# A fused attention and expert kernel: the key parts of batch 2 and later copied from SBUF straight into the score stack, through two buffers

## The chip, the cores and the metric

The kernel runs on one core of one Trainium2 chip. The metric is the device time of one execution in microseconds (us). Work is spread over TensorE (PE, with its weight loads as PEld), VectorE (DVE), ScalarE (ACT), GpSimd (POOL) and SyncE (SP), whose queue issues nearly all DMAs; the DMAs of that queue run on 16 DMA engines.

## The reference, cut to what matters

```
x = x + tanh(g_xattn) * xattn(layernorm(x), ctx, ctx)     # 16 batches, 112 queries, 375 keys, 16 heads of 16
x = x + tanh(g_ffn) * ffn(layernorm(x))                   # 8 experts, top-1 routing, and a shared expert

q, k, v = (query @ Wq.T, key @ Wk.T, value @ Wv.T) split into heads
attn = softmax(einsum('bhqd,bhkd->bhqk', q, k) * HEAD_DIM ** -0.5)
out = einsum('bhqk,bhkd->bhqd', attn, v) merged @ Wo.T + bo
```

## The kernel before

The first 315 us are the attention, batch by batch, software-pipelined by hand: the order of every engine's instructions is the order in which the code is written, and semaphores couple the engines. The rest is the router, the shared expert and 21 tiles of routed rows.

Scores are made from bf16 parts: each fp32 key is cut into three bf16 parts (part 0, 1, 2), each query too, and six products of parts are summed in one matmul, since the six pairs of parts are stacked on the contraction axis. `kst[p]` (keys, 96 rows = 6 pairs x 16 dimensions, plus two rows for the maximum) and `qst[p]` (queries) are that stack, one of each for even batches (p = 0) and odd ones (p = 1). The lists `K_PARTS` and `Q_PARTS` say which part stands in which 16 rows. The columns of a stack are 16 heads of 375 keys; heads 0 to 7 are the first half (`hh` or `o` = 0), heads 8 to 15 the second.

While batch b is worked on, the stack of batch b + 2 is made, in these steps for each half: `project_k` on PE gives the keys; `first_part` (ACT), `rest` (DVE), `second_part` (ACT) and `third_part` (POOL) cut them into `kp`, which lies as 128 partitions (16 dimensions x 8 heads) by 3 parts by 375 keys, and raise `k3_ok`. Then SP stores `kp` to a tensor in DRAM (`k_parts_dram`, `store_keys`), waits until that has landed (`k_out`) and loads it back as stack rows (`load_keys`: three DMAs of 48, 32 and 16 rows, 6000 bytes a row). The turn through DRAM moves the dimension to the partition axis. Queries of all batches are stored at the start (`store_queries`, six copies, one per pair) and loaded one batch and half at a time (`load_queries`, one DMA with 112 queries, 224 bytes, per piece). A half of the stack may be overwritten once batch b has read it, which `sc_done` says: after `scores(b, p, 0, 2)` for the first half, after `scores(b, p, 1, 2)` for the second. `kp` is one buffer for all batches.

PE takes batch b + 2 up one batch later: in `batch(b + 1)`, right behind the first `scores`, `max_scores` makes the scores of heads 0 and 1 of the batch after, waits for `k_in` and `q_in` of the first half, and goes on two heads at a time; heads 8 and 9 (second half) come behind `scores(b + 1, p, 1, 0)`. DVE takes the maximum of each head (`negmax`).

SP's queue runs in order, and a wait on it stops all DMAs behind it. In one batch of the loop it holds, in this order: both `store_keys`, the first half's `load_stack` (queries, then three key loads), the second half's, the context of batch b + 4, and then a pair of expert weights (even batches) or cleared rows (odd ones).

Batches 0 and 1 are the start: the queries of batch 0 go from SBUF to the stack directly by twelve small DMAs (`spread_first_queries`), and ACT's `q_first(3, o)`, which cuts the last group of queries, waits until the queries of group 1 have left the same buffer (`q_out`).

Of the kernel before, what the change touches and what calls it, by code (L numbers as in the profile page):

```python
# [34 lines left out]
NK = 375  # L35
# [14 lines left out]
K_PARTS = [0, 1, 2, 0, 1, 0]  # L50
Q_PARTS = [0, 0, 0, 1, 1, 2]
# [18 lines left out]
def build(nc, x, ctx, g_xattn, g_ffn, Wq, Wk, Wv, Wo, bo, ln_w, ln_b, router_w, gate_w, up_w, down_w,  # L70
          sh_gate, sh_up, sh_down, out):
    stack = ExitStack()
    with stack:
# [16 lines left out]
        k_dram = nc.dram_tensor("k_parts_dram", [B, 2, PARTS, HD, HH, NK], BF16).ap()  # L90
        q_dram = nc.dram_tensor("q_parts_dram", [2, NPAIR, HD, HH, T], BF16).ap()
# [51 lines left out]
        kp = sb("kp", [P, 2, PARTS, NK], BF16, scope=s1)  # L143
# [178 lines left out]
        def _(sp):  # L322
# [33 lines left out]
            def store_keys(b, o):  # L356
                sp.wait_ge(k3_ok, 2 * b + o + 1)
                sp.dma_start(k_dram[bass.ds(b, 1), o].rearrange("a t d e k -> (d e) (a t) k"), kp[:, o, :, :])\
                    .then_inc(k_out[o], 16)

            def load_keys(b, p, hh):
                sp.wait_ge(k_out[hh], 16 * b + 16)
                src = k_dram[bass.ds(b, 1), hh]
                row = 0
                for n in (3, 2, 1):
                    sp.dma_start(kst[p][row:row + n * HD, hh * HH * NK:(hh + 1) * HH * NK],  # L366
                                 src[:, 0:n].rearrange("a t d e k -> (a t d) (e k)")).then_inc(k_in[p][hh], 16)
                    row += n * HD

            def load_queries(b, p, hh):  # L370

                sp.dma_start(qst[p][0:ROWS, hh * HQ:(hh + 1) * HQ].rearrange("p (e q) -> p e q", q=S),
                             q_dram[hh, :, :, :, bass.ds(b * S, S)].rearrange("t d e q -> (t d) e q"))\
                    .then_inc(q_in[p][hh], 16)

            def load_stack(b, p, hh):
                sp.wait_ge(sc_done, 6 * b - 12 + 3 * hh + 3)
                load_queries(b, p, hh)
                load_keys(b, p, hh)

            def store_queries(g):

                for o in range(2):
                    sp.wait_ge(q3_ok, 2 * g + o + 1)
                    row = 0
                    for part, n in enumerate((3, 2, 1)):
                        sp.dma_start(q_dram[o, row:row + n, :, :, g * GT:(g + 1) * GT].rearrange("t d e q -> (d e) t q"),
                                     qp[g % 2][o][:, part:part + 1, :].broadcast_to([P, n, GT])).then_inc(q_out[g % 2][o], 16)
                        row += n
# [8 lines left out]
            for o in range(2):  # L398
                store_keys(0, o)
            load_ctx_after(2, 0)  # L400
            for o in range(2):
                load_keys(0, 0, o)
# [3 lines left out]
            for o in range(2):  # L406
                store_keys(1, o)
            load_ctx_after(3, 1)
            for o in range(2):
                load_keys(1, 1, o)  # L410
                sp.wait_ge(q_out[0][o], 16 * PARTS)
                load_queries(1, 1, o)
# [43 lines left out]
            for e in range(B // 2 - 3, E):  # L456
                expert(e)
# [30 lines left out]
        def _(pe):  # L488
# [101 lines left out]
            def max_scores(b, p, heads):  # L590

                for h in heads:
                    if h % HH == 0:
                        pe.wait_ge(k_in[p][h // HH], 24 * (b - p) + 48)
                        if isinstance(b, int) and b == 0:
                            pe.wait_ge(q_first_in[h // HH], 16 * NPAIR)
                        else:
                            pe.wait_ge(q_in[p][h // HH], 8 * (b - p) + 16 * p)
# [329 lines left out]
        def _(act):  # L928
# [27 lines left out]
            def second_part(b, o):  # L956
                act.wait_ge(kr_ok, 2 * b + o + 1)
                copy(kp[:, o, 1, :], kr[:, o, :]).then_inc(k2_ok, 1)
# [29 lines left out]
            for o in range(2):  # L988
                first_part(0, o)
            second_part(0, 0)  # L990
            put_weight(2, wqT[:, :, :], b2, 2)
            second_part(0, 1)
# [8 lines left out]
            for o in range(2):  # L1001
                first_part(1, o)
            for o in range(2):
                second_part(1, o)
# [29 lines left out]
            def batch(b, p):  # L1034
# [3 lines left out]
                if exists(b + 2):  # L1038
                    first_part(b + 2, 0)
                exps(b, 0, 1)  # L1040
                if exists(b + 2):
                    second_part(b + 2, 0)
                    first_part(b + 2, 1)
                exps(b, 0, 2)
                if exists(b + 2):
                    second_part(b + 2, 1)
# [64 lines left out]
            for o in range(2):  # L1111
                act.wait_ge(k_out[o], 16 * B)
# [83 lines left out]
        def _(ve):  # L1196
# [45 lines left out]
            def rest(b, o):  # L1242

                ve.wait_ge(k1_ok, 2 * b + o + 1)
                need(ve, k3_ok, 2 * b - 1 + o)
                nc.vector.tensor_tensor(kr[:, o, :], (b4, b5)[o][:, 0:NK], kp[:, o, 0, :], ALU.subtract).then_inc(kr_ok, 1)
# [41 lines left out]
            rest(0, 0)  # L1288
            norm_x(0)
            rest(0, 1)  # L1290
# [11 lines left out]
            for o in range(2):  # L1302
                rest(1, o)
# [45 lines left out]
            def batch(b, p, first=False):  # L1349
# [7 lines left out]
                if exists(b + 2):  # L1357
                    rest(b + 2, 0)
# [4 lines left out]
                if exists(b + 2):  # L1363
                    rest(b + 2, 1)
# [326 lines left out]
        def _(pool):  # L1691
# [38 lines left out]
            def third_part(b, o):  # L1730
                pool.wait_ge(k2_ok, 2 * b + o + 1)
                nc.gpsimd.tensor_tensor(kp[:, o, 2, :], kr[:, o, :], kp[:, o, 1, :], ALU.subtract).then_inc(k3_ok, 1)  # L1732

            group_rstd(0)
            for o in range(2):
                third_part(0, o)
# [4 lines left out]
            for o in range(2):  # L1741
                third_part(1, o)
# [47 lines left out]
            def batch(b):  # L1790
                scale_out(b - 1)
                if exists(b + 2):
                    third_part(b + 2, 0)
                    third_part(b + 2, 1)

            for o in range(2):
                third_part(2, o)
            batch(1)
            with pool.Fori(2, B - 3) as b:
                batch(b)  # L1800
            batch(B - 3)
            rsqrt(2 * G, slice(0, B - GB))
            batch(B - 2)
            shift(0)
            base(0)
            batch(B - 1)
# [73 lines left out]
```

## Time and profile before

| what | value |
|---|---|
| time, median of 3 runs | 534.2 us (532.03 to 537.34) |
| the profiled execution's own time | 532.84 us |
| its span, first to last instruction | 531.1 us |
| mean granted TensorE clock | 0.982 |

The profile is of one execution. Its span is 1.7 us shorter than its own time, and its time is 1.4 us below the median. Times inside the trace count from the start of the span.

### The profile page before, as it was taken

What the parts mean: (1) busy time and instruction counts of PE and PEld (TensorE: products, weight loads), DVE (VectorE), ACT (ScalarE), POOL (GpSimd) and SP (SyncE); (2) the same over time, 40 slices, a digit from 0 to 9 for tenths busy, and PEclk for the clock granted to TensorE, in tenths of its full rate; (3) what the DMA queues carried; (4) which work ended last, traced back from release to release, by engine and by line L of the source; (5) the groups of instructions that cost most, each with busy time, mean ns of one, the idle gap of its engine ahead of it and who ended that gap; (6) DMA issues with size and microseconds to landing.
All of it is one profiled execution on the core that took longest, in us unless ns stands there. A gap on an engine that the chain in (4) does not pass through costs nothing.

```text
span 531.1 us, 13410 instructions
## 1 busy us (share of the span) xinstructions
PE 475.1 (89%) x4548; PEld 385.8 (73%) x4549; DVE 386.5 (73%) x859; ACT 267.2 (50%) x409; POOL 165.1 (31%) x169
## 2 busy tenths in 40 slices
PE   4677589999999999999999888799999999999992
PEld 3454468877788778777788666678887788888882
DVE  4895577887878778777879978976633777777761
ACT  2441566655666556655666365112113566666650
POOL 6432112220122102211124534542065245454542
PEclk9999699999999999999999999989999999999998
DMA  8989776598676976878866960081133221222200
GB/s 205 216 203 213 244 151 167 137 237 186 149 212 170 220 176 147 206 173 197 200 166 156 243 217 1 1 316 36 35 104 100 68 77 53 72 68 66 72 20 0
DMA packets 79459, 75.42 MB, mean 142 GB/s; under 512 B 31083, under 2 KB 70336, under 8 KB 79426
## 3 DMA queue, kind: packets, MB, share of 16 engines
q1 hardware_dynamic: 76642, 69.46, 52.4%
q0 software_dynamic: 2784, 5.52, 3.3%
q8 instruction: 20, 0.33, 0.3%
q14 instruction: 13, 0.11, 0.1%
HBM read 52.53 MB, written 23.91 MB: 144 GB/s over the span
## 4 chain that ended last, share of the span: by engine, by line
PE 44%; DVE 16%; DMA 14%; issue 8%; SPq 7%; POOL 7%; ACT 2%; DVEq 0%; POOLq 0%; ACTq 0%
DMA kst<-k_parts_dram 9%; PE single L893 7%; PE single L862 6%; PE single L874 6%; DVE negmax L1314 5%; PE single L641 4%; PE pair L490 3%; PE single L600 3%; POOL sorted_rows_dram L1824 3%; POOL kp L1732 3%; PE single L649 3%; DMA k_parts_dram<-kp 3%; SPq L366 2%; PE single L519 2%; PE single L765 2%
## 5 line engine op out<-in xcount | busy, mean ns | idle before, releaser
L1314 DVE TENSOR_REDUCE negmax<-single 112x1 f32<-112x375 f32 x256 | 126.8, 537 | 10.7 <-PE single L600 9.3
L1024 ACT ACTIVATE pT<-pair 128x896 f32<-128x896 f32 (+1 forms) x96 | 88.0, 917 | 36.1 <-PE pair L623 36.1
L600 PE MATMUL single<-kst,qst 96*112 96x375 bf16 x256 | 71.0, 344 | 19.1 <-DVE negmax L1314 9.7
L1787 POOL TENSOR_TENSOR scaled<-turned,rec 128x448 f32<-128x448 f32 x16 | 15.1, 941 | 177.1 <-DVE rec L1332 177.1
L623 PE MATMUL pair<-qst,kst 98*128 98x112 bf16 x768 | 54.8, 215 | 3.3 <-ACT qst L930 2.1
L600 PEld LDWEIGHTS single<-kst,qst 96*112 96x112 bf16 x256 | 28.4, 130 | 38.8 <-DVE negmax L1314 20.9
L623 PEld LDWEIGHTS pair<-qst,kst 98*128 98x128 bf16 x768 | 41.3, 99 | 13.4 <-issue 7.7
L519 PE MATMUL single<-ctxT,wkT 128*128 128x376 f32 x192 | 44.0, 369 | 2.9 <-ACT ctxT L930 1.7
L641 PE MATMUL single<-pT,vst 128*17 128x112 f32 (+1 forms) x1536 | 45.8, 260 | 0.0
L1840 POOL DMA_INDIRECT out<-resid,who x21 | 30.6, 1459 | 47.8 <-DVE resid L1651 45.5
L531 PE MATMUL single<-wvT,ctxT 128*128 128x256 f32 (+1 forms) x288 | 42.9, 293 | 0.0
L1732 POOL TENSOR_TENSOR kp<-kr,kp 128x375 bf16<-128x375 f32 x32 | 28.0, 877 | 41.1 <-ACT kp L930 41.1
L893 PE MATMUL single<-ed,hrT 128*128 x168 | 39.8, 380 | 0.8 <-ACT hrT L930 0.8
L641 PEld LDWEIGHTS single<-pT,vst 128*17 128x17 f32 (+1 forms) x1536 | 37.5, 97 | 3.1 <-ACT pT L1024 2.3
L1089 ACT ACTIVATE silu<-single 128x448 f32<-128x448 f32 x16 | 8.7, 546 | 60.8 <-PE single L765 53.2
L519 PEld LDWEIGHTS single<-ctxT,wkT 128*128 128x128 f32 x192 | 35.1, 202 | 4.0 <-ACT ctxT L930 1.9
L531 PEld LDWEIGHTS single<-wvT,ctxT 128*128 128x128 f32 (+1 forms) x288 | 36.4, 186 | 1.6
L930 ACT ACTIVATE qst<-single 2x896 bf16<-2x896 bf16 x32 | 29.1, 910 | 10.8 <-PE single L610 9.8
L893 PEld LDWEIGHTS single<-ed,hrT 128*128 128x128 f32 x168 | 30.3, 190 | 4.3 <-issue 1.0
L930 ACT ACTIVATE kp<-single 128x375 bf16<-128x375 f32 x32 | 15.5, 485 | 31.0 <-PE single L519 30.8
L862 PE MATMUL single<-tg_round,xsT 128*128 128x512 f32 x84 | 30.1, 439 | 1.0 <-issue 0.5
L649 PE MATMUL single<-woT,att 128*112 128x256 f32 x128 | 30.4, 379 | 0.0
(180 smaller groups left out, 923.7 us busy)
## 6 DMA issues: line engine op xcount, KB each, us to landing
k_parts_dram<-kp SPq DMA_DIRECT2D x32, 281.2 KB, 3.4
kst<-k_parts_dram SPq DMA_DIRECT2D x32, 281.2 KB, 4.9
kst<-k_parts_dram SPq DMA_DIRECT2D x32, 187.5 KB, 4.9
qst<-q_parts_dram SPq DMA_DIRECT2D x30, 168.0 KB, 5.1
cin<-in_ctx SPq DMA_DIRECT2D x16, 256.0 KB
eu<-in_L_ffn_up_w SPq DMA_DIRECT2D x8, 512.0 KB, 6.4
ed<-in_L_ffn_down_w SPq DMA_DIRECT2D x8, 512.0 KB, 7.1
eg<-in_L_ffn_gate_w SPq DMA_DIRECT2D x8, 512.0 KB, 6.9
```

Of the source, the lines that this page charges most:

```text
L519: mm = nc.tensor.matmul((b4, b5)[o][:, 0:NK + 1], wkT[:, w, k, o * P:(o + 1) * P], ctxT[p][:, c, k, :], start=(n + k == 0), stop=(n + k == 3))
L531: mm = nc.tensor.matmul((b4, b5)[o][0:n, (c % 2) * D:(c % 2 + 1) * D], ctxT[p][:, a, k, k0:k0 + n], wvT[:, w, k, :], start=(j + k == 0), s ...
L600: nc.tensor.matmul((b2, b3)[h % 2][0:S, 0:NK], qst[p][0:ROWS, h * S:(h + 1) * S], kst[p][0:ROWS, h * NK:(h + 1) * NK], start=True, stop=Tr ...
L623: mm = nc.tensor.matmul(pair[:, at:at + S], kst[p][:, hd * NK + k0:hd * NK + k0 + P], qst[p][:, hd * S:(hd + 1) * S], start=True, stop=True)
L641: mm = nc.tensor.matmul(b6[32 * j:32 * j + VW, col:col + S], vst[p][0:n, c, hh * HH + h, :], pT[hh][0:n, c, h * S:(h + 1) * S], start=(c = ...
L649: mm = nc.tensor.matmul(b7[0:S, 0:D], att[:, g * S:(g + 1) * S], woT[:, g, :], start=(g == 0), stop=(g == 3))
L862: mm = nc.tensor.matmul(b3, xsT[:, a, k * P:(k + 1) * P], tg[w][:, k * FF:(k + 1) * FF], start=(n + k == 0), stop=(n + k == 3))
L893: mm = nc.tensor.matmul(b7[:, 0:D], hrT[:, f * P:(f + 1) * P], ed[:, bass.ds(e, 1), f, :].rearrange("p a d -> p (a d)"), start=(f == 0), s ...
L930: return nc.scalar.activation(o, i_, ACT.Copy, scale=scale)
L1024: nc.scalar.activation(pT[hh][0:n, c, :].rearrange("p (a n) -> p a n", a=2), pair[0:n, :].rearrange("p (a n) -> p a n", a=2)[:, :, 0:4 * S ...
L1314: nc.vector.tensor_reduce(negmax[:, h:h + 1], (b2, b3)[h % 2][0:S, 0:NK], AX.X, ALU.max, negate=True).then_inc(red, 1)
L1732: nc.gpsimd.tensor_tensor(kp[:, o, 2, :], kr[:, o, :], kp[:, o, 1, :], ALU.subtract).then_inc(k3_ok, 1)
```

## The change

The keys of batch 2 and later no longer pass through DRAM. As soon as a half is cut into parts and the stack is free, SP issues six DMAs from `kp` in SBUF to `kst` in SBUF, one for each pair (`spread_keys`): 128 pieces of 750 bytes, from 128 partitions into 16. For that there are two sets of key parts, one for even batches (`kp0`) and one for odd ones (`kp1`); the second lies in the place of the last expert's weights in `eu` and `ed`, whose load now waits until the last keys have left it. `first_part` waits for the copies of two batches before and no longer for the store of the batch before. Batches 0 and 1 still go through DRAM, but now stored six times, in the order of the stack, and loaded by one DMA a half.

The two lists of parts change places. Queries are therefore stored once per part (three DMAs for a group and half, rows of 224 bytes in DRAM), and loaded by three DMAs of 48, 32 and 16 rows with 1792 bytes a row. In a batch of SP's queue the first half's queries and keys come first, then the context, then the second half. POOL's loop is written for two batches a turn, since the buffers now alternate.

```diff
-K_PARTS = [0, 1, 2, 0, 1, 0]
-Q_PARTS = [0, 0, 0, 1, 1, 2]
+K_PARTS = [0, 0, 0, 1, 1, 2]
+Q_PARTS = [0, 1, 2, 0, 1, 0]
...
-        kp = sb("kp", [P, 2, PARTS, NK], BF16, scope=s1)
+        kp0 = [sb(f"kp0{o}", [P, PARTS, NK], BF16, scope=s1) for o in range(2)]
+
+        kp1 = [w[:, E - 1].rearrange("p k f -> p (k f)").bitcast(BF16)[:, 0:PARTS * NK].rearrange("p (t n) -> p t n", n=NK)
+               for w in (eu, ed)]
+        kp = (kp0, kp1)
...
+            def store_first_keys(b, o):
+
                 sp.wait_ge(k3_ok, 2 * b + o + 1)
+                row = 0
+                for part, n in enumerate((3, 2, 1)):
+                    sp.dma_start(k_dram[b, o, row:row + n].rearrange("t d e k -> (d e) t k"),
+                                 kp[b][o][:, part:part + 1, :].broadcast_to([P, n, NK])).then_inc(k_out[o], 16)
+                    row += n
...
+            def spread_keys(b, p, o):
+
+                sp.wait_ge(k3_ok, 2 * b + o + 1)
+                for n, part in enumerate(K_PARTS):
+                    sp.dma_start(kst[p][n * HD:(n + 1) * HD, o * HH * NK:(o + 1) * HH * NK].rearrange("d (e k) -> d e k", k=NK),
+                                 kp[p][o][:, part, :]).then_inc(k_in[p][o], 16)
+
+            def load_queries(b, p, hh):
+                need(sp, sc_done, 6 * b - 12 + 3 * hh + 3)
+                src = q_dram[hh, bass.ds(b, 1)]
                 row = 0
                 for n in (3, 2, 1):
+                    sp.dma_start(qst[p][row:row + n * HD, hh * HQ:(hh + 1) * HQ],
+                                 src[:, 0:n].rearrange("a t d e q -> (a t d) (e q)")).then_inc(q_in[p][hh], 16)
                     row += n * HD
...
+                    for part in range(PARTS):
+                        sp.dma_start(q_dram[o, GB * g:GB * g + GB, part].rearrange("b d e q -> (d e) b q"),
+                                     qp[g % 2][o][:, part, :]).then_inc(q_out[g % 2][o], 16)
...
             def batch(b, p):
                 if exists(b + 2):
-                    store_keys(b + 2, 0)
-                    store_keys(b + 2, 1)
-                    load_stack(b + 2, p, 0)
-                    load_stack(b + 2, p, 1)
+                    load_queries(b + 2, p, 0)
+                    spread_keys(b + 2, p, 0)
                 if exists(b + 4):
                     load_ctx_after(b + 4, p)
+                if exists(b + 2):
+                    load_queries(b + 2, p, 1)
+                    spread_keys(b + 2, p, 1)
...
             for e in range(B // 2 - 3, E):
+                if e == E - 1:
+                    for o in range(2):
+                        sp.wait_ge(k_in[1][o], 8 * NPAIR * (B - 2) + 16)
                 expert(e)
...
-            def first_part(b, o):
+            def first_part(b, p, o):
                 act.wait_ge(kmm, 2 * b + o + 1)
-                need(act, k_out[o], 16 * b)
-                copy(kp[:, o, 0, :], (b4, b5)[o][:, 0:NK]).then_inc(k1_ok, 1)
+                if isinstance(b, int) and b < 4:
+                    need(act, k_out[o], 16 * PARTS * (b - 1))
+                else:
+                    act.wait_ge(k_in[p][o], 8 * NPAIR * (b - 2 - p) + 16)
+                copy(kp[p][o][:, 0, :], (b4, b5)[o][:, 0:NK]).then_inc(k1_ok, 1)
```

In SP's queue, an even batch of the loop stood like this before, from both key stores to the first half's loads (ISA and REGISTER_ALU are instructions that move no data; the names are out<-in, and the words in brackets the semaphores waited for):

```order
L358 ISA [waits k3_ok]
L358 DMA k_parts_dram<-kp 128x3x375
L357 REGISTER_ALU
L358 ISA [waits k3_ok]
L358 DMA k_parts_dram<-kp 128x3x375
L377 ISA
L372 ISA [waits sc_done]
L372 DMA qst<-q_parts_dram 96x8x112
L362 ISA
L366 DMA kst<-k_parts_dram 48x3000 [waits k_out0]
L366 DMA kst<-k_parts_dram 32x3000
L366 DMA kst<-k_parts_dram 16x3000
```

The same place of SP's queue in the changed kernel:

```order
L386 ISA [waits sc_done]
L386 DMA qst<-q_parts_dram 48x896
L386 DMA qst<-q_parts_dram 32x896
L386 DMA qst<-q_parts_dram 16x896
L376 ISA
L378 DMA kst<-kp 16x8x375 [waits k3_ok]
L378 DMA kst<-kp 16x8x375 x5
L335 ISA
L329 ISA [waits ct_done]
L329 DMA cin<-in_ctx 128x2x256
L331 ISA
L331 DMA cin<-in_ctx 119x256
```

The wait for the second half's `k3_ok` has gone from ahead of the first half's DMAs, the wait for a landing in DRAM (`k_out0`) has gone altogether, and the context has come forward between the halves.

In SP's queue at the start, the keys of batch 1 and the second stack stood like this before:

```order
L358 DMA k_parts_dram<-kp 128x3x375 [waits k3_ok] x2
L325 DMA cin<-in_ctx 128x2x256 [waits ct_done]
L327 DMA cin<-in_ctx 119x256
L366 DMA kst<-k_parts_dram 48x3000 [waits k_out0]
L366 DMA kst<-k_parts_dram 32x3000
L366 DMA kst<-k_parts_dram 16x3000
L372 DMA qst<-q_parts_dram 96x8x112 [waits q_out00]
L366 DMA kst<-k_parts_dram 48x3000 [waits k_out1]
```

And in the changed kernel, where `eu` and `ed` are the second set of key parts:

```order
L365 DMA k_parts_dram<-eu 128x3x375 [waits k3_ok]
L365 DMA k_parts_dram<-eu 128x2x375
L365 DMA k_parts_dram<-eu 128x375
L365 DMA k_parts_dram<-ed 128x3x375 [waits k3_ok]
L365 DMA k_parts_dram<-ed 128x2x375
L365 DMA k_parts_dram<-ed 128x375
L329 DMA cin<-in_ctx 128x2x256 [waits ct_done]
L331 DMA cin<-in_ctx 119x256
L371 DMA kst<-k_parts_dram 96x3000 [waits k_out0]
L386 DMA qst<-q_parts_dram 48x896 [waits q_out00]
L386 DMA qst<-q_parts_dram 32x896
L386 DMA qst<-q_parts_dram 16x896
```

Two key stores have become six, three key loads of a half one, and one query load three; the stores of the queries of group 1 follow behind these in both.

## Rows read from the trace of the kernel before

**Rows 1.** Page: busy us, share of the span and instructions of each engine.

```profile
PE 475.1 (89%) x4548; PEld 385.8 (73%) x4549; DVE 386.5 (73%) x859; ACT 267.2 (50%) x409; POOL 165.1 (31%) x169
```

**Rows 2.** Page: the chain that ended last, its first line.

```profile
DMA kst<-k_parts_dram 9%; PE single L893 7%; PE single L862 6%; PE single L874 6%; DVE negmax L1314 5%; PE single L641 4%; PE pair L490 3%; PE single L600 3%; POOL sorted_rows_dram L1824 3%; POOL kp L1732 3%; PE single L649 3%; DMA k_parts_dram<-kp 3%; SPq L366 2%; PE single L519 2%; PE single L765 2%
```

**Rows 3.** PE in time: scores (L623), then heads 0, 1 (L600); start, us.

```profile
69.10 0.57 PE L623 MATMUL pair<-qst,kst 98*128 98x112 bf16 x8
...
76.15 0.57 PE L623 MATMUL pair<-qst,kst 98*128 98x112 bf16 x8
78.09 0.53 PE L600 MATMUL single<-kst,qst 96*112 96x375 bf16 x2 [1.37 <-DMA kst<-k_parts_dram]
...
93.90 0.57 PE L623 MATMUL pair<-qst,kst 98*128 98x112 bf16 x8
94.31 0.49 PE L600 MATMUL single<-kst,qst 96*112 96x375 bf16 x2
...
212.53 0.57 PE L623 MATMUL pair<-qst,kst 98*128 98x112 bf16 x8
213.89 0.52 PE L600 MATMUL single<-kst,qst 96*112 96x375 bf16 x2 [0.80 <-DMA kst<-k_parts_dram]
...
219.17 0.57 PE L623 MATMUL pair<-qst,kst 98*128 98x112 bf16 x8
...
229.89 0.57 PE L623 MATMUL pair<-qst,kst 98*128 98x112 bf16 x8
```

**Rows 4.** Busy time by stretch: twelve batches, the first, the last, one between.

```profile
79.05:281.95 202.90, 193.95 (x2651) 159.52 (x2644) 159.81 (x365) 124.35 (x180) 32.35 (x36) 1.00 0.77 183
...
79.05:95.23 16.18, 15.91 (x231) 13.27 (x224) 13.08 (x30) 10.04 (x15) 2.70 (x3) 1.00 0.76 177
...
265.87:281.95 16.08, 15.90 (x231) 13.30 (x224) 13.15 (x35) 10.13 (x15) 2.70 (x3) 1.00 0.71 173
...
197.50:214.85 17.35, 16.20 (x231) 13.31 (x224) 13.45 (x32) 10.39 (x15) 2.69 (x3) 1.00 0.73 163
```

**Rows 5.** POOL and SP in time, the batch that starts at 212.53.

```profile
219.45 0.91 POOL L1732 TENSOR_TENSOR kp<-kr,kp 128x375 bf16<-128x375 f32 x1 [1.33 <-ACT kp L930]
221.34 0.85 POOL L1732 TENSOR_TENSOR kp<-kr,kp 128x375 bf16<-128x375 f32 x1 [0.99 <-ACT kp L930]
...
223.80 1.46 SPq L366 DMA_DIRECT2D kst<-k_parts_dram  x3
227.60 0.58 SPq L372 DMA_DIRECT2D qst<-q_parts_dram  x1
```

**Rows 6.** The chain in time, 219 to 231: its last steps.

```profile
224.90 5.96 DMA kst<-k_parts_dram
```

**Rows 7.** The first queries' DMAs (L395): issue on SP, time to landing.

```profile
24.84 7.76 SPq L395 DMA_DIRECT2D qst<-qp  x12
...
DMA to landing us min/median/max: 2.0/3.3/5.7
```

**Rows 8.** Stretches as in rows 4, for their last columns: DMA share, GB/s.

```profile
22.90:30.30 7.40, 4.44 (x25) 3.63 (x25) 7.30 (x23) 2.97 (x7) 1.77 (x4) 1.00 0.99 186
31.30:31.60 0.30, 0.30 (x2) 0.18 (x1) 0.30 (x1) 0.16 (x1) 0.30 (x1) 1.00 0.46 96
69.25:70.00 0.75, 0.74 (x11) 0.39 (x8) 0.72 (x3) 0.71 (x2) 0.54 (x1) 1.00 1.00 344
207.50:209.00 1.50, 1.50 (x9) 1.18 (x8) 0.69 (x2) 0.43 (x1) 0.00 (x0) 1.00 0.88 102
53.00:58.00 5.00, 1.02 (x2) 0.34 (x2) 2.16 (x4) 3.03 (x5) 1.77 (x2) 0.71 1.10 357
```

**Rows 9.** SP and ACT in time at the start.

```profile
32.64 3.76 SPq L387 DMA_DIRECT2D q_parts_dram<-qp  x6
...
53.44 0.54 ACT L930 ACTIVATE qp<-pair 128x448 bf16<-128x448 f32 x1 [7.08 <-DMA q_parts_dram<-qp]
```

**Rows 10.** The chain in time at the start: its DMAs.

```profile
36.44 4.64 DMA k_parts_dram<-kp
...
50.57 4.72 DMA q_parts_dram<-qp
```

More of the change, by code:

```diff
@@ new lines, in load_first_keys @@
+            def load_first_keys(b, o):
+                sp.wait_ge(k_out[o], 16 * PARTS * (b + 1))
+                sp.dma_start(kst[b][0:ROWS, o * HH * NK:(o + 1) * HH * NK],
+                             k_dram[b, o].rearrange("t d e k -> (t d) (e k)")).then_inc(k_in[b][o], 16)
+            def spread_keys(b, p, o):
[3 more added lines that the diff above has]
+                                 kp[p][o][:, part, :]).then_inc(k_in[p][o], 16)
@@ L988, in _ @@
             for o in range(2):
-                first_part(0, o)
-            second_part(0, 0)
+                first_part(0, 0, o)
+            second_part(0, 0, 0)
             put_weight(2, wqT[:, :, :], b2, 2)
-            second_part(0, 1)
+            second_part(0, 0, 1)
             act.wait_ge(wT_done, 3)
@@ L1110, in _ @@
             act.wait_ge(vmm, 2 * B)
-            for o in range(2):
-                act.wait_ge(k_out[o], 16 * B)
+            for p in range(2):
+                for o in range(2):
+                    act.wait_ge(k_in[p][o], 8 * NPAIR * (B - 2) + 16)
             round_shared(rw_hi, rw_raw)
@@ L1240, in rest_wv, with rest @@
                                         wvT[:, 0].rearrange("p k d -> p (k d)"), ALU.subtract).then_inc(wlo_ok, 1)
-            def rest(b, o):
+            def rest(b, p, o):
                 ve.wait_ge(k1_ok, 2 * b + o + 1)
                 need(ve, k3_ok, 2 * b - 1 + o)
-                nc.vector.tensor_tensor(kr[:, o, :], (b4, b5)[o][:, 0:NK], kp[:, o, 0, :], ALU.subtract).then_inc(kr_ok, 1)
+                nc.vector.tensor_tensor(kr[:, o, :], (b4, b5)[o][:, 0:NK], kp[p][o][:, 0, :], ALU.subtract).then_inc(kr_ok, 1)
             def put_values(b, p):
@@ L1287, in _ @@
             group_statistics(0)
-            rest(0, 0)
+            rest(0, 0, 0)
             norm_x(0)
-            rest(0, 1)
+            rest(0, 0, 1)
             rest_wv()
@@ L1302, in _ @@
             for o in range(2):
-                rest(1, o)
+                rest(1, 1, o)
             norm_x(2)
@@ L1357, in batch @@
                 if exists(b + 2):
-                    rest(b + 2, 0)
+                    rest(b + 2, p, 0)
                 if nxt:
@@ L1363, in batch @@
                 if exists(b + 2):
-                    rest(b + 2, 1)
+                    rest(b + 2, p, 1)
                 if nxt:
@@ L1741, in _ @@
             for o in range(2):
[L1742 removed]
+                third_part(1, 1, o)
             for o in range(2):
@@ L1788, in scale_out, with batch @@
                                         ALU.mult).then_inc(scaled_ok, 1)
-            def batch(b):
+            def batch(b, p):
                 scale_out(b - 1)
                 if exists(b + 2):
-                    third_part(b + 2, 0)
-                    third_part(b + 2, 1)
+                    third_part(b + 2, p, 0)
+                    third_part(b + 2, p, 1)
             for o in range(2):
[L1797 to L1801, printed above, removed]
+                third_part(2, 0, o)
+            batch(1, 1)
+            with pool.Fori(1, B // 2 - 2) as i:
+                batch(2 * i, 0)
+                batch(2 * i + 1, 1)
+            batch(B - 4, 0)
+            batch(B - 3, 1)
             rsqrt(2 * G, slice(0, B - GB))
-            batch(B - 2)
+            batch(B - 2, 0)
             shift(0)
             base(0)
-            batch(B - 1)
+            batch(B - 1, 1)
             shift(1)
```

59 lines of the change are left out of this document (19 added, 40 removed).

## The prediction

> **What bounds the kernel now.** I read the page's engine and chain lines first. PE is busy for 89% of the span [rows 1], so little is to be had outside its gaps; the costliest entry of the chain is no instruction but a transfer, the load of keys into the stack, with 9% [rows 2], some 48 us. That share is not what it can give back, since the transfer runs beside PE. So next I read PE in time at the start of each batch [rows 3]. Where the keys are there in time, heads 0 and 1 begin 0.41 us behind the scores (93.90 to 94.31). At 212.53 they begin 1.36 us behind, 0.95 more; PE's idle time ahead of them is put down to the key load. From heads 0 and 1 to the next batch's scores it is 16.00 us (213.89 to 229.89). A batch without the wait is thus 16.00 + 0.41 = 16.41 us, against 17.35 [rows 4].
>
> The twelve batches from 79.05 to 281.95 take 202.90 us, the first and the last of them 16.18 and 16.08 without a wait [rows 4]. The ten between take 170.64, and at 16.41 would take 164.1: **6.5 us** of waiting. DVE is busy for 13.5 of such a batch's 17.35 us and ACT for 10.4 [rows 4], so PE is what remains when the wait goes; a batch at 16.41 is near PE's own 16.2.
>
> Why the keys are late is seen on POOL and SP [rows 5]. The first half's part 2 is ready at 220.36, but SP first waits for the second half's (222.19), issues both stores, then the queries, then at 223.80 the key loads, whose last lands 5.96 us after 224.90 [rows 6], at 230.86; heads 0 and 1 were wanted at 229.89 + 0.41 = 230.30. The stack itself was free from 219.74, the end of the scores at 219.17 [rows 3].
>
> **The change, part by part.**
>
> *Loop, first half.* I count from the batch's first scores, with the 0.95 of waiting taken out. The stack is free at 219.74 - 212.53 - 0.95 = 6.26, the parts are ready at 6.88, and the keys are wanted at 16.41 + 0.41 = 16.82. SP now issues three query loads, for which I take the 1.46 us of three key loads [rows 5], until 7.8. Then come six key copies. The nearest row is the first queries, also SBUF to SBUF, 128 partitions to 16: 7.76 us for twelve, 0.65 each, landing after 2.0 to 5.7 us, 3.3 in the median [rows 7]. The last copy's issue begins at 7.8 + 5 x 0.65 = 11.05; it lands at 14.4, at the worst 16.8. The wait goes, with 2.4 us to spare or none.
>
> *Loop, second half.* The stack is free at 13.97: SP's query load of that half starts at 227.60 [rows 5], about 0.15 behind the scores, so at 227.45 - 212.53 - 0.95. Copies run until 19.4, the last lands at about 22, at worst 24.4; heads 8 and 9 come 8.5 us into the next batch, at 24.9. SP then issues a pair of expert weights and is through before 4 of the next batch, ahead of its next wait at 6.26, so nothing piles up on SP.
>
> *The DMA engines.* What hides the copies is idle DMA time: the share is 0.77 over the loop now [rows 4]. The store (281 KB a half, at 344 GB/s [rows 8]) and its load go, the queries get 1792-byte rows where 224-byte rows ran at 102 GB/s [rows 8], and twelve copies of 96,000 bytes come. Their price is the open one. One first-query copy of 28.7 KB shows as a pulse of 0.30 us at share 0.46 [rows 8]. Scaled by its busy time (0.14 us), 96,000 bytes take 0.46 us, and SP's 0.65 sets the pace; scaled by its length they take 1.0 us. I take 0.85, nearer the upper end: at 22.9 to 30.3 the loads into 48, 32 and 16 stack rows ran at 186 GB/s with the engines full, where stores from 128 partitions ran at 344 [rows 8], so few destination partitions do cost. A batch then holds 12 x 0.85 = 10.2 us of copies, 344 KB of queries at 186 GB/s (1.85), 384 KB of context at 344 (1.1), and 1049 KB of weights or 395 KB of cleared rows, on average 722 KB (2.1): 15.25 us, below 16.41. Behind a pair of weights the copies start about 1 us later, and of that I leave 0.5 us in all as not won.
>
> A rule speaks against this. The Trainium skill, "SBUF — State Buffer", section "Door 1: The DMA port swizzle", has partitions 0 to 15 reach 4 of 16 ports, with 104 GB/s measured, where 128 partitions reach all. By it a copy takes an estimated 96,000 / 104 GB/s = 0.92 us, a batch 16.1; the 186 GB/s of the stack loads agree in kind, and the pulse's peak does not.
>
> *Other batches.* The start of batch 14 shows another 0.4 us. At batch 1 (76.15) the wait is 1.94 - 0.41 = 1.53 us [rows 3]. There the stack is freed at 69.7, behind the scores of 69.10 [rows 3], queries end at 71.3, the sixth copy lands at 74.5 + 3.3 = 77.8 or by 0.85 us a copy at 78.2, with 76.56 wanted: between 0 and 1.7 of wait remain. I take 1.0, a gain of 0.5. The last expert's load now waits for keys that left 10 us earlier; the expert tiles begin after 400. Nothing.
>
> *Start.* Here the change adds. The chain passes through the store of batch 1's keys, landing at 41.08, and the queries of group 1, landing at 55.29 [rows 10], and ACT stands 7.08 us for the latter [rows 9], all engines behind it. New on SP ahead of that: four more key stores at about 0.58 us each (the 3.76 us for six stores [rows 9]), +2.3 us on SP; two query loads more a half stand against two key loads fewer. On the DMA engines the key stores double (+0.56 MB, 1.7 us), but the second stack's queries fall from 3.3 us (at 102 GB/s) to 1, and its key loads get all 96 rows at once: at 344 instead of 186 GB/s they save up to 2.8. The query stores halve in bytes, but have 1536 pieces of 224 bytes for a group and half, where 768 pieces of 896 bytes took 2.0 us at 357 GB/s [rows 8]. A piece costs between 17 ns (the pulse: 0.14 us for 8 on each engine) and 31 ns (the load at 102 GB/s at share 0.88): 1.7 to 3.0 us. I walked SP and the queue through the start with both: the group lands 3.6 us earlier or 0.8 later. The stores' source is SBUF as the pulse's is, so I take the side nearer to it, **-1.5 us**.
>
> *Sum.* 6.5 + 0.4 - 0.5 + 0.5 + 1.5 = 8.4 us. The profiled execution took 532.84, so 524.4; it lies 1.4 below the median, so in the terms of the median **525.8 us**.
>
> **The rivals.**
>
> *The copies fill the DMA engines.* At 1.0 us a copy a batch holds 17.05 us, above 16.41 and about the 16.91 of today's mean (202.90 / 12): the gain of the loop is gone, +1.7 us, and with the start 533.5. For it: the 186 GB/s. Against: the pulse. Every 0.1 us a copy beyond that adds 14 us (12 copies, 12 batches); at 1.1, 548. Decided at 0.98 us a copy. The skill's rule above gives the first of these at a few per cent under its rate.
>
> *Slower: the small query stores.* Should a 224-byte piece into DRAM cost 64 ns, twice the dearest row, then the two stores of group 0 take 12.3 us where 4 stood, and group 1's come behind them: by the same walk 10 to 14 us later for ACT, with no cover, since PE has nothing else then. 524.4 + 1.5 + 12 + 1.4 = about 539; the break-even is near 48 ns. Against: pieces into DRAM took 40 ns with 896 bytes (357 GB/s) and 35 with 750 (344 GB/s) [rows 8], a line that comes to 16 ns at 224, about the pulse's 17. The skill, "DMA: Bandwidth & Descriptors", section "Specifications", asks at least 512 bytes for line rate and says that less is read, modified and written; no row of this trace writes such pieces to DRAM.
>
> *It moves the wait.* Nine issues for four make the second half late (24.4 against 24.9 at worst), or a short wait stays at each batch: half of the loop's gain, 529.5.
>
> **How the numbers follow.** Forecast 62%; copies at about 1.0 us 13%, above that 5%; dear small stores 8%; a wait that stays or moves 12%. 1% of 534.2, 5.3 us, is about what a measurement of this kernel can tell from no change: faster means below 528.9, slower above 539.5. Forecast and a third of the moved wait are faster: 0.66. Copies at 1.0, the rest of the moved wait and half of the dear stores: 0.24; slower is the other half and the copies above 1.0, 0.10. The range: all terms at their good ends (6.9 + 1.5 + 3.6 = 12 us, and no distance to the median) give 521; upward it takes in the copies at 1.0 us with the start's bad end: 521 to 535.
>
> **What would show it.** Right: no idle time of PE before heads 0 and 1 put down to a key transfer, batches of 16.4 us, DVE the next releaser; the copies about 0.65 us apart on SP; the DMA share of the loop about as before with fewer bytes; the ACT wait of the start at or below 7 us. Wrong: batches of 17 us with a full DMA share; copies that land 6 us or more after issue; a start whose queries land past 56.

## The result and the profile after

| what | before | after |
|---|---|---|
| median of 20 runs | 536.25 us (532.03 to 539.31) | 531.6 us (527.32 to 535.94) |
| ratio | | 0.9927, 95% interval 0.9902 to 0.9952 |
| profiled execution | 532.84 us, span 531.1, clock 0.982 | 531.56 us, span 529.8, clock 0.967 |

The change wins 0.7%; 1.6% was forecast. The ratio is of fast runs alone (two of the 20 after, above 535.5 us, were slow), so it is not the quotient of the two medians, which is 0.991. The page of the changed kernel, its engines and its chain:

```profile
PE 477.9 (90%) x4548; PEld 389.6 (74%) x4549; DVE 386.9 (73%) x859; ACT 267.1 (50%) x409; POOL 166.0 (31%) x169
...
DVE negmax L1329 9%; PE single L904 7%; PE single L652 6%; PE single L873 6%; PE single L885 6%; PE single L660 5%; PE single L611 4%; PE single L530 4%; PE pair L501 3%; PE single L542 3%; PE pair L634 3%; POOL sorted_rows_dram L1841 3%; P
```

The key load, 9% of the chain before [rows 2], is gone from it; DVE's `negmax` leads it now. PE's waits between 62 and 296 us (what is waited for; us in total, times, longest) name DVE alone:

```profile
PE single L611 <- DVE negmax L1329: 3.8, 5, 1.6
PE single L621 <- DVE mparts L1338: 3.0, 14, 0.2
```

**The loop.** One batch in time, on PE (scores, heads 0 and 1, the next batch's scores, heads 0 and 1; answers to [rows 3]):

```profile
209.08 0.57 PE L634 MATMUL pair<-qst,kst 98*128 98x112 bf16 x8
209.48 0.49 PE L611 MATMUL single<-kst,qst 96*112 96x375 bf16 x2
...
225.43 0.57 PE L634 MATMUL pair<-qst,kst 98*128 98x112 bf16 x8
225.83 0.49 PE L611 MATMUL single<-kst,qst 96*112 96x375 bf16 x2
```

SP's queue in that batch (answers to [rows 5]), and how long the copies of L378 took to land (answers to [rows 6, 7]):

```profile
215.47 1.27 SPq L386 DMA_DIRECT2D qst<-q_parts_dram  x3
216.89 3.80 SPq L378 DMA_DIRECT2D kst<-eu  x6
220.97 0.40 SPq L329 DMA_DIRECT2D cin<-in_ctx  x1
221.55 0.29 SPq L331 DMA_DIRECT2D cin<-in_ctx  x1
223.13 1.25 SPq L386 DMA_DIRECT2D qst<-q_parts_dram  x3
224.53 3.89 SPq L378 DMA_DIRECT2D kst<-ed  x6
```

```profile
DMA to landing us min/median/max: 3.1/3.9/5.1
```

Counted from the batch's scores at 209.08, the first half's copies begin at 7.8 us, the second half's at 15.5, and SP is through at 19.3. Heads 0 and 1 follow their scores by 0.40 us. Stretches of this trace (us, busy time of PE, PEld, DVE, ACT and POOL, granted clock, DMA share, GB/s): the twelve batches, which answer to [rows 4], and two stretches of the copies, of the second half's and of the first half's:

```profile
79.38:275.69 196.31, 191.50 (x2650) 159.27 (x2644) 159.99 (x365) 124.44 (x181) 33.02 (x36) 1.00 0.82 153
...
209.10:212.10 3.00, 3.00 (x74) 2.51 (x71) 2.20 (x6) 1.83 (x2) 0.00 (x0) 1.00 0.70 128
218.80:221.40 2.60, 2.60 (x23) 2.28 (x22) 1.58 (x4) 1.72 (x2) 0.00 (x0) 1.00 1.15 130
```

The twelve batches take 196.31 us instead of 202.90 [rows 4]: 6.59 won, where 6.5 was forecast.

**The start.** ACT's wait for the queries of group 1, and SP's queue ahead of their stores (L395; answers to [rows 9]); then the chain's DMAs there (answers to [rows 10]):

```profile
54.87 0.54 ACT L941 ACTIVATE qp<-pair 128x448 bf16<-128x448 f32 x1 [9.80 <-DMA q_parts_dram<-qp]
```

```profile
14.89 3.43 SPq L365 DMA_DIRECT2D k_parts_dram<-kp  x6
...
36.83 1.64 SPq L365 DMA_DIRECT2D k_parts_dram<-eu  x3
38.51 1.69 SPq L365 DMA_DIRECT2D k_parts_dram<-ed  x3
40.25 0.52 SPq L329 DMA_DIRECT2D cin<-in_ctx  x1
40.81 0.40 SPq L331 DMA_DIRECT2D cin<-in_ctx  x1
42.87 0.34 SPq L371 DMA_DIRECT2D kst<-k_parts_dram  x1
43.26 1.35 SPq L386 DMA_DIRECT2D qst<-q_parts_dram  x3
46.06 0.31 SPq L371 DMA_DIRECT2D kst<-k_parts_dram  x1
46.41 1.35 SPq L386 DMA_DIRECT2D qst<-q_parts_dram  x3
47.81 0.28 SPq L421 DMA_DIRECT2D woT<-in_L_xattn_bo  x1
48.13 13.12 SPq L395 DMA_DIRECT2D q_parts_dram<-qp  x18
```

```profile
17.52 7.64 DMA k_parts_dram<-kp
...
39.58 6.46 DMA k_parts_dram<-ed
...
49.13 5.66 DMA q_parts_dram<-qp
```

Here the time goes. Batch 0's and batch 1's keys are stored by six DMAs each, SP waits twice for the landing of batch 1's (from 41.21 to 42.87 and from 44.61 to 46.06), and group 1's stores begin at 48.13. ACT stands 9.80 us instead of 7.08 [rows 9].

**TensorE's clock.** Behind the loop it falls to its lower level (1.2 of 2.4 GHz, a granted clock of 0.50) in three stretches of this trace:

```profile
296.00:300.00 4.00, 4.00 (x27) 3.62 (x27) 3.32 (x7) 0.93 (x2) 3.92 (x3) 0.57 0.94 296
314.00:320.00 6.00, 5.70 (x21) 3.44 (x22) 2.06 (x4) 2.55 (x3) 5.25 (x3) 0.50 0.00 0
342.00:346.00 4.00, 3.96 (x15) 3.59 (x16) 2.76 (x11) 1.09 (x2) 1.82 (x5) 0.50 0.46 151
```

The first trace of the kernel before has one such stretch behind the loop, between 345 and 349:

```profile
342.00:346.00 4.00, 1.72 (x7) 1.48 (x8) 3.87 (x13) 0.55 (x1) 1.28 (x1) 0.90 0.01 3
346.00:350.00 4.00, 4.00 (x19) 3.42 (x18) 2.95 (x5) 1.09 (x2) 3.51 (x10) 0.67 0.86 304
```

Eight output matmuls inside the second stretch (L660) took 3.43 us, where 1.94 was taken before (L649). So two losses stood against the loop's gain, the start and the clock. Theory A, with which the experiments began, held the change to blame for both; its rivals put the loss on the small query stores, on a gain that the loop does not have, or on a clock that has nothing to do with the change.

### The profile page after: what moved, and what is told of

Read it like the earlier page. It is cut to its first block, busy times and chain, and to the rows that moved or that the text cites. A ratio compares the mean times of both kernels' runs of the same rounds, so it can differ in the third digit from the quotient of the medians.

```text
span 529.8 us, 13441 instructions
## 1 busy us (share of the span) xinstructions
PE 477.9 (90%) x4548; PEld 389.6 (74%) x4549; DVE 386.9 (73%) x859; ACT 267.1 (50%) x409; POOL 166.0 (31%) x169
## 4 chain that ended last, share of the span: by engine, by line
PE 57%; DVE 21%; issue 6%; DMA 5%; SPq 4%; POOL 3%; ACT 2%; DVEq 1%; ACTq 0%; POOLq 0%
DVE negmax L1329 9%; PE single L904 7%; PE single L652 6%; PE single L873 6%; PE single L885 6%; PE single L660 5%; PE single L611 4%; PE single L530 4%; PE pair L501 3%; PE single L542 3%; PE pair L634 3%; POOL sorted_rows_dram L1841 3%; PE single L621 3%; PE single L776 2%; DVE mparts L1336 2%
## 5 line engine op out<-in xcount | busy, mean ns | idle before, releaser
L542 PE MATMUL single<-wvT,ctxT 128*128 128x256 f32 (+1 forms) x288 | 44.0, 299 | 0.0
L542 PEld LDWEIGHTS single<-wvT,ctxT 128*128 128x128 f32 (+1 forms) x288 | 37.6, 192 | 1.6
L660 PE MATMUL single<-woT,att 128*112 128x256 f32 x128 | 31.8, 393 | 0.0
L941 ACT ACTIVATE ctxT<-single 128x375 fp32r<-128x375 f32 x32 | 15.2, 482 | 27.9 <-PE single L501 27.7
L1633 DVE TENSOR_TENSOR tg_rest<-eg,tg_round 128x1024 fp32r<-128x1024 f32 x21 | 25.7, 1225 | 4.7 <-PE single L873 4.4
```

The source lines that it names most:

```text
L542: mm = nc.tensor.matmul((b4, b5)[o][0:n, (c % 2) * D:(c % 2 + 1) * D], ctxT[p][:, a, k, k0:k0 + n], wvT[:, w, k, :], start=(j + k == 0), s ...
L660: mm = nc.tensor.matmul(b7[0:S, 0:D], att[:, g * S:(g + 1) * S], woT[:, g, :], start=(g == 0), stop=(g == 3))
L941: return nc.scalar.activation(o, i_, ACT.Copy, scale=scale)
```

## Experiments

They ran on several chips, where the kernel before took 537.7, 537.4 and 535.1 us in the median; ratios are to its runs on the same chip.

**The loop alone.** Only the direct copies and their two buffers remain; lists of parts, query stores and loads, and the first keys are as before.

```diff
-K_PARTS = [0, 0, 0, 1, 1, 2]
-Q_PARTS = [0, 1, 2, 0, 1, 0]
+K_PARTS = [0, 1, 2, 0, 1, 0]
+Q_PARTS = [0, 0, 0, 1, 1, 2]
...
+                sp.dma_start(k_dram[b, o].rearrange("t d e k -> (d e) t k"), kp[b][o][:, :, :]).then_inc(k_out[o], 16)
```

> Only the loop's part of the change: two buffers of key parts and six direct copies a half for batch 2 and on; the start, the lists of parts, the query stores and the query loads are those of the kernel before. Theory A (the loop's gain is whole, the changed kernel lost about 2.7 us of it at the start and some 4 us in stretches at half clock behind the loop): batches of 16.4 us with no key wait, ACT's wait at the start back at about 7.1 us (9.8 in the changed kernel), batch 1's scores near 76 instead of 78, so about 2 us below the changed kernel: 529.6 us, ratio 0.988; the stretches at half clock between 296 and 322 appear again, since nothing behind the loop differs. Rival B (the gain of the loop is mostly a matter of which run was profiled): ratio 0.994 to 1.000 and batches of 16.4 all the same. Rival C (query rows of 1792 bytes are needed for it, since the DMA engines fill up): batches of 16.9 or more, ratio 0.997 or above.

Measured: 528.42 us, ratio 0.983 (0.977 to 0.989); the twelve batches take 196.2 us. The three stretches at half clock are there. The start is better than in the changed kernel but not back: ACT waits 9.0 us, where A had said 7.1, since the first of batch 1's two key stores landed 1.2 us later than before. B is out, its 0.994 lies above the interval, and the batches show the gain whole; C is out too, since with 224-byte query rows they are as short.

**Every key directly.** Batches 0 and 1 use the six copies as well.

```diff
-                store_first_keys(0, o)
+                spread_keys(0, 0, o)
...
-                store_first_keys(1, o)
+                spread_keys(1, 1, o)
```

> The changed kernel with the keys of batches 0 and 1 also copied directly, so that no key passes through DRAM: per half six copies instead of three stores and a load. Theory A (the start lost by what stands on SP's queue ahead of group 1's query stores, and by the waits for key stores to land): both turns through DRAM go (7.6 and 6.5 us from issue to landing in the changed kernel), SP reaches group 1's stores about 1.5 us earlier (46.6 instead of 48.1), heads 0 and 1 of batch 0 a little earlier, ACT's wait 8 instead of 9.8 us; 530.0 us, ratio 0.989. Rival B (the small query stores themselves set the landing): ACT's wait stays at 9.5 us or more and the time at 531.6, ratio 0.993.

Measured: 527.58 us, 0.981 (0.975 to 0.987). SP reaches group 1's stores at 47.59, ACT waits 8.2 us, batch 0's first scores come at 58.05 (59.61 in the changed kernel). A: the time is better than it said, the gain on SP smaller (0.5 us, where 1.5 was expected), since twelve copies keep SP longer than six stores and two loads; no landing is waited for.

**Early store.** Group 1's queries are stored right behind group 0's, ahead of batch 1's keys.

```diff
             store_queries(0)
+            store_queries(1)
...
-            for g in range(1, G):
+            for g in range(2, G):
```

> The changed kernel with the stores of group 1's queries moved in SP's queue from behind batch 1's stack to right behind those of group 0, ahead of batch 1's keys. Theory A (the start is set by the place of these stores in the queue): ACT's wait falls from 9.8 to 2 to 4 us, batch 1's stack is filled 2 us later (about 50 instead of 48) and is wanted only at about 60, so 6 us are won by batch 0's scores: 525.6 us, ratio 0.980. Rival B (small stores): twice 1536 pieces of 224 bytes now stand one behind the other in the DMA queue, the landing moves little, ACT's wait stays above 7 us and batch 1's keys come late: 530 to 533 us. Rival D (ACT's wait covered nothing, since DVE or another wait ends last there): the wait goes and the time stays within 1 us of 531.6.

Measured: 526.29 us, 0.979 (0.974 to 0.985). ACT's long wait is gone, and the first scores come at 54.42. Another wait, smaller, takes its place, for batch 1's queries:

```profile
49.70 0.54 ACT L942 ACTIVATE qp<-pair 128x448 bf16<-128x448 f32 x1 [2.28 <-PE pair L583]
```

```profile
54.42 0.55 PE L635 MATMUL pair<-qst,kst 98*128 98x112 bf16 x8 [1.32 <-ACT qst L942]
57.58 0.84 PE L612 MATMUL single<-kst,qst 96*112 96x375 bf16 x2 [2.60 <-DMA qst<-q_parts_dram]
```

B and D are out: the place in the queue, not the small pieces, set the start.

**Both.** The two edits together.

> The two edits of the other kernels together: all keys copied directly, and group 1's query stores right behind those of group 0. Theory A: the two add up, 6 us from the stores and about 1 from the direct keys, as less is left to wait for: 524.6 us, ratio 0.978. Rival B (small stores set the start): no better than the kernel that only copies all keys directly, 530 us. Rival D: 531 us.

Measured: 524.88 us, 0.977 (0.972 to 0.982); PE no longer waits for batch 1's queries.

**The changed kernel again**, beside kernels with fillers.

> The changed kernel once more, beside the three kernels with filler matmuls, so that all share one chip and the same runs of the kernel before. Theory A (the loop gives about 8 us, the start takes some 3 back, half-clock stretches behind the loop some 4): three such stretches again, near 296, 314 and 343, mean granted clock 0.965 to 0.970, ratio 0.990 to 0.994. Rival E (the mean clock is the chip's, not the kernel's): here the mean of the changed kernel's runs is within 0.002 of the mean of the kernel before, and its ratio is 0.985 to 0.988.

Measured: 530.34 us, 0.989 (0.985 to 0.993), three stretches at half clock, mean clock 0.968 over 12 runs against 0.972 of the kernel before. Its start was later than in the first trace: group 1's stores begin at 50.41, ACT waits 10.6 us, first scores come at 62.21. The clock is as A said; the ratio lies between A's (0.990 to 0.994) and E's (0.985 to 0.988).

**Fillers in the changed kernel.** Matmuls whose result no one reads, in PE's idle time behind the loop, for instance in batch 14:

```diff
+            def fill(out_, n, rows=P):
+                for _ in range(n):
+                    nc.tensor.matmul(out_[0:rows, 0:NK + 1], wkT[:, 0, 0, 0:rows], ctxT[1][:, 0, 0, :], start=True, stop=True)
...
+                if isinstance(b, int) and b == B - 2:
+                    pe.wait_ge(kr_ok, 2 * B)
+                    fill(b4, 3)
                 maxima(2, 3)
```

> The changed kernel with 26 matmuls that no one reads, put on PE where it idles behind the loop: 3 and 2 of 376 columns in batch 14 (idle 0.96 and 0.47 us there), 3 and 6 in batch 15 (1.0 and 1.6 us), and 12 of 448 columns in the first group of the shared expert (3.5 us). Theory A (PE's idle time there is what lowers its clock, and the half clock costs 4 us or more): the granted clock stays at 1.00 from 290 to 350, the step from the last heads' maxima to the last scores takes 14.1 us as in the kernel before (17.0 in the changed one), and the time falls by 4 us, to 527.5 or a ratio of 0.985. Rival F (the clock falls for another reason, such as the chip's state): the stretches stay, and the fillers cost up to 1 us. Rival G (the clock stays up but DVE sets the pace there): windows at 1.00, and less than 1 us of gain.

Measured: 528.29 us, 0.985 (0.981 to 0.990). The clock stays up:

```profile
296.00:300.00 4.00, 3.44 (x28) 2.16 (x27) 3.95 (x10) 1.58 (x2) 2.29 (x2) 1.00 0.81 175
306.00:350.00 44.00, 40.61 (x424) 32.35 (x423) 38.63 (x96) 15.70 (x24) 18.42 (x18) 1.00 0.30 103
```

From the last maxima to the last scores it takes 14.13 us instead of 16.96 in the changed kernel. So filling PE's idle time holds the clock up here, and F is out. G is out by the 2.8 us in the trace; the intervals of the two kernels' ratios overlap, so the runs alone would not show it. The median fell by 2.1 us, half of what I had put on it.

**Fillers in the kernel before.**

> The kernel before with the same 26 filler matmuls. If the kernel before loses as much to half clock behind its loop as the changed one (its profiled run showed one such stretch, at 344 to 350, against three), it gains as much as the changed kernel does by them, 4 us, ratio 0.992, and then the clock is no reason for the small gain of the change. If the stretches came with the change, it gains 1 us at most, ratio 0.998 to 1.0.

Measured: 534.61 us, 0.995 (0.992 to 0.9985): some 2.5 us won, as much as in the changed kernel within what these runs can tell. This speaks against the second half of theory A. The clock stays up here too:

```profile
300.00:350.00 50.00, 46.28 (x503) 36.95 (x494) 43.58 (x107) 21.19 (x31) 23.72 (x18) 1.00 0.35 111
```

**All of it.** Keys directly, early store, and 36 fillers: the 26 and ten in the start.

```diff
+            fill(b7, 4, ROWS)
             batch(0, 0, 0, first=True)
...
                 scores(b, p, 0, 0)
+                if first:
+                    fill(b7, 6, ROWS)
                 maxima(0, 1)
```

> The kernel with all keys copied directly and the early store of group 1's queries (524.9 us, ratio 0.977), with the 26 fillers and 10 more in the start: 4 ahead of batch 0's first scores (idle 1.3 us) and 6 behind them (idle 2.0 us). Theory A: no stretch at half clock between 54 and 64 either, batch 0 in 16.5 us instead of 18.7, and 6 us less in all: 519 us, ratio 0.966. Rival F: 525 us or a little more. Rival G: 524 us.

Measured: 517.93 us, 0.965 (0.961 to 0.969), the fastest of all. Full clock throughout the former stretches, in the start too:

```profile
54.00:70.00 16.00, 14.16 (x157) 11.31 (x160) 12.89 (x29) 10.91 (x18) 1.82 (x3) 1.00 0.86 151
284.00:350.00 66.00, 61.61 (x607) 49.39 (x607) 58.02 (x139) 24.03 (x36) 31.00 (x25) 1.00 0.48 149
```

Batch 0 takes 16.59 us from its first scores to batch 1's (18.67 in the same kernel without fillers).

**The old queries.** The changed kernel with the queries stored and loaded as before.

```diff
+                    for n in (3, 2, 1):
+                        sp.dma_start(q_dram[o, row:row + n, :, :, g * GT:(g + 1) * GT].rearrange("t d e q -> (d e) t q"),
+                                     qp[g % 2][o][:, 0:n, :]).then_inc(q_out[g % 2][o], 16)
+                        row += n
```

> The changed kernel with the queries' form of the kernel before alone: stored six times in pieces of 896 bytes, loaded by one DMA with 224-byte rows; keys as in the changed kernel. Theory A (what the start lost stands on the side of the key stores): SP reaches group 1's query stores as late as in the changed kernel, about 49, the twice as large query stores land later (5 us after issue instead of 3.3), first scores 1 to 2 us later than in the changed kernel, 531.5 to 532.5 us. Rival B (the small query stores are the loss): first scores 2 us earlier, 528 us.

Measured: 533.31 us, 0.995 (0.992 to 0.9985). SP reaches the stores at 48.69, first scores come at 60.99 (59.61, 62.21 and 62.27 in the three traces with the changed start). The small stores are not the loss; in time to landing they are the cheaper ones: 4.7 to 5.0 us in the median with 896-byte pieces, 3.0 to 3.4 with 224-byte ones.

**The loop alone again, and the kernel before again.**

> The loop's part of the change alone once more, now on one chip with the kernel that has the old queries and with the kernel before. Theory A: first scores near 59 (59.6 to 62.3 in three runs of the changed kernel), ratio 0.983 to 0.986, below the changed kernel's 0.989 to 0.993. If the start of the changed kernel is no loss: 0.990.

Measured: 528.95 us, 0.988 (0.983 to 0.992), first scores at 58.98. The ratio lies between the two expectations, the start is as A said. The kernel with the old queries, on the same chip, differs from this one only in the lists of parts and in how the keys of batches 0 and 1 are stored and loaded: with that, group 1's stores begin at 48.69 instead of 46.10, batch 0's first scores come 2.0 us later, and the median is 4.4 us longer.

> The kernel before, for a second trace of it. Ratio 1.000. If it loses to half clock behind its loop what the changed kernel does (the fillers gave 2.5 us there and 2.1 in the changed kernel), this trace shows two or three such stretches between 300 and 352 where the first showed one, and a mean clock near 0.972, its mean over 23 runs, instead of 0.982.

Measured: 534.78 us, ratio 1.002 (0.9985 to 1.005), mean clock 0.972. The trace shows stretches at the lower clock in the same three places as the changed kernel, the second and third of them shorter (six us from 316 have 0.72 in the mean, where those from 314 had 0.50):

```profile
300.00:304.00 4.00, 3.91 (x24) 3.62 (x23) 2.70 (x6) 1.52 (x3) 3.92 (x3) 0.57 1.06 333
316.00:322.00 6.00, 4.39 (x27) 2.47 (x24) 3.60 (x6) 3.24 (x6) 5.92 (x4) 0.72 0.00 0
344.00:350.00 6.00, 5.88 (x25) 5.11 (x26) 4.89 (x15) 1.63 (x3) 3.67 (x10) 0.72 0.55 196
```

**The kernel before with early store and fillers.**

> The kernel before with group 1's query stores right behind those of group 0 and with all 36 fillers, so that it stands beside the fastest kernel (517.9 us, ratio 0.965) with the start's wait and the half clock out of both. Theory A (the loop's gain was all there, 7 to 8 us, and start and clock hid it in the changed kernel): key waits of the loop still there, batches of 16.9 us in the mean, 526 us, ratio 0.979, and 8 us between the two. If the loop's gain were smaller than the trace said: 521 to 523 us, ratio 0.972.

Measured: 527.05 us, 0.984 (0.980 to 0.988). Against the kernel with all of it (0.965) that is 9 to 10 us. Their traces: 6.9 us between batch 1's scores and the last maxima (233.77 and 226.84), and 2.5 up to batch 1's scores (73.01 and 70.48), where ACT waits in batch 0 for one of the later query stores to land, a wait that the other kernel does not have:

```profile
65.68 0.92 ACT L1046 ACTIVATE pT<-pair 128x896 f32<-128x896 f32 x1 [2.32 <-DMA q_parts_dram<-qp]
```

## Why the prediction was wrong

The marks of the traces (us; first scores of batch 0 and batch 1, last maxima of the attention, end of the span; twelve batches as in the loop above):

| kernel | batch 0 | batch 1 | twelve batches | last maxima | end |
|---|---|---|---|---|---|
| before | 58.26 | 76.15 | 202.90 | 310.65 | 531.1 |
| before again | 57.74 | 75.65 | 201.56 | 309.17 | 531.0 |
| before, fillers | 58.93 | 76.99 | 203.11 | 311.80 | 530.9 |
| after | 59.61 | 78.06 | 196.31 | 305.56 | 529.8 |
| after again | 62.21 | 80.91 | 196.60 | 308.73 | 533.2 |
| after, fillers | 62.27 | 80.77 | 196.30 | 307.11 | 526.2 |

- **The loop: right.** In the first pair of traces 6.6 us, in the means of three 202.52 - 196.40 = 6.1; forecast 6.5. The places on SP came out as walked: copies from 7.8 and SP through at 19.3 us, 19.4 forecast.
- **A copy's price: not settled, and not what set the pace.** The second half's copies moved 128 GB/s with 0.70 of the engines' time, the first half's 130 GB/s with 1.15: scaled to a share of 1, 96,000 bytes take an estimated 0.53 and 0.85 us, where the pulse gave 0.46 and the forecast took 0.85. SP's 0.63 to 0.65 us an issue sets the pace, and the rival of full DMA engines (1.0 us a copy) is out by the batches' length. The Trainium skill, "SBUF — State Buffer", section "Door 1: The DMA port swizzle", has 104 GB/s measured into partitions 0 to 15; the trace moved 128 and 130 GB/s with several copies, into different rows of the stack, under way at once, so it does not decide what one copy alone reaches.
- **Batch 1: all of its wait went.** From its scores to the turn of its maxima it is 0.82 us in all traces after, and 2.40, 1.37 and 2.49 in the three of before: 1.3 won in the mean, 0.5 forecast.
- **Batch 14: the 0.4 did not come.** The key wait there went, but PE then stands 0.96 us instead of 0.49 for `negmax`: at full clock the batch takes 16.24 us in the first trace before and 16.23 in the changed kernel with fillers. Nor do the traces show the 0.5 us set aside for copies behind a pair of weights.
- **The start: the step that failed.** I had it give 1.5 us. Batch 1's first scores come 1.9 us later in the first pair, and 79.91 - 76.26 = 3.65 later in the means of three, so the term was off by 3.4 to 5.2. I had priced batch 1's four added key stores (2.3 us of SP), but let savings on the DMA engines outweigh them. In the traces group 1's stores begin at 45.88, 45.12 and 45.45 before, at 48.13, 50.41 and 49.93 after: 4.0 us later in the mean. Of these, 1.5 us are there by the end of group 0's stores (batch 0's added stores, and the later landing for which SP waits), 2.3 are batch 1's stores, and 1.6 is the wait for its second half to land, of which there was next to none before; shorter issues of context and loads give 1.3 back. From there to ACT the changed kernel is faster, 6.7 to 7.6 us against 7.6 to 8.7, so the part of the reasoning on query stores held in its direction, with 0.9 us in the mean (the changed kernel with the old stores took 7.4): a 224-byte piece took 224 x 16 / 190 GB/s = 19 ns (below), between the 17 and 31 of the forecast. So the step that failed took the start for a gain: two terms do not stand in its sum, the 1.5 us from batch 0's stores and the 1.6 of waiting for a landing, and the 2.3, priced right, was set against savings on the DMA engines of which the traces show only the 0.9. The remaining 0.6 us arises in batch 0 itself, from its first scores to batch 1's. PE is busy 0.5 us longer there, at a lower mean clock (first traces before and after; 0.80 in all three before, 0.77 to 0.78 after):

```profile
58.26:76.15 17.89, 15.60 (x164) 12.54 (x165) 13.30 (x31) 11.13 (x18) 1.79 (x3) 0.80 0.56 151
59.61:78.06 18.45, 16.10 (x165) 12.97 (x165) 13.44 (x31) 11.11 (x18) 1.83 (x3) 0.78 0.48 93
```

- **The clock** was not in the forecast, and behind the loop it costs some 2 to 3 us, in both kernels alike as far as the fillers tell: they give a factor of 0.9853 / 0.9891 = 0.996 after and 0.995 before. My first reading, that the three stretches were new, rested on a first trace of before that had only one of them; it fell with the second trace and the fillers. Whether the change makes the stretches longer stays open: they are longer in both traces after than in the two of before.
- **The sum.** -6.1 (loop) - 1.3 (batch 1) + 3.65 (start) is -3.8; measured are -4.65 in the medians, a ratio of 0.993 and, in the second comparison, 0.989. In the forecast the start stood with -1.5; no other term is off by as much. Part of the distance from 525.8 is the base: 20 runs of the kernel before have a median of 536.25, 2 us above that of three. With the start left as it was, the loop's part alone gives 0.983 and 0.988, and with the start's order mended the forecast's 1.6% is passed.

What stays open: why the first of batch 1's key stores landed 1.2 us later in one of two traces of the loop's part alone, whose queue is there that of the kernel before; and why the changed start varies by 2.6 us between traces (59.61 to 62.27), where the old one varies by 1.2.

## What to carry to other kernels

Ask of every queue that runs in order not only what is issued ahead of the DMA that others wait for, but which landings are waited for there; two lines moved (the early store) gave more than the start had lost. A gain in a loop is carried to the end only as far as the stages before and after it stay as they were, so each of them needs its own mark in time. And where two profiled executions differ in a mean clock, take a second trace of each before the difference is put down to the change.

## What the runs showed of the hardware

- PE's clock fell to its lower level behind short idle times, such as 0.96 and 0.47 us in batch 14 of the changed kernel, while the same kernel's loop, busy for 191.5 of 196.3 us, stayed at 1.00. The idle times alone do not decide it: in batch 15 PE stood for 1.01 us and then for 1.6 in the first traces of both kernels, and the matmuls behind them ran at full clock before and at half clock after.

```profile
319.39 0.97 PE L749 MATMUL single<-xfT,rw_hi 128*8 128x448 f32 x4 [1.61 <-DVE xfT L1434]
314.30 1.65 PE L760 MATMUL single<-xfT,rw_hi 128*8 128x448 f32 x4 [1.60 <-DVE xfT L1449]
```

  26 fillers held it at 1.00 from 306 to 350 in one trace of each kernel. Ten more held it at 1.00 in the start of the fastest kernel (54 to 70 above), but not throughout in the last kernel above, where 68 to 72 had 0.58.
- Pieces of 224 bytes into DRAM ran at half the rate of those of 896, so that one costs half as much for a quarter of the bytes. The changed kernel's start (the last numbers are granted clock, DMA share, GB/s):

```profile
54.00:58.00 4.00, 1.02 (x2) 0.34 (x2) 2.16 (x4) 1.71 (x4) 1.03 (x1) 0.51 1.29 190
```

  Against 357 GB/s at 53 to 58 before [rows 8] that is 19 ns a piece instead of 40, with 16 engines at work. The Trainium skill, "DMA: Bandwidth & Descriptors", section "Specifications", asks for 512 bytes for line rate; the trace agrees, with 190 against 357 GB/s. With half the bytes to store, the small pieces still came out ahead.
